# Self attention: the steps of a group reordered from narrow to wide to narrow, and the halves of the maxima with them

### What is the reference?

```python
q = q.reshape(B, T, NH, HS).transpose(0, 2, 1, 3)      # B 2, T 1024, NH 16, HS 16; k and v alike
att = jnp.einsum('bhqd,bhkd->bhqk', q, k) * scale
att = jnp.where(causal[None, None], att, jnp.float32(-jnp.inf))
att = jax.nn.softmax(att, axis=-1)
y = jnp.einsum('bhqk,bhkd->bhqd', att, v)
...
return y @ Wo + bo
```

### Which lines change?

The steps of a group, written as their query columns, were 512, 384, 256, 128, 512, 384, 256, 128, 512, 512, 512, 512 and are now 128, 256, 384, 512, 512, 512, 512, 512, 512, 384, 256, 128. The diagonal steps are now steps 0 to 3 and 8 to 11 of a group in place of 0 to 7, and the cut of the future follows. The halves of the maxima are the same 24 in another order: by steps of the group beside which they run, their key columns were (384,512), (512,128), (512,256), (512,384), (512,512), (512,128), (512,256), (512,384), (512,512), (128,256), (384,512), (128,256) and are now (384,128), (512,128), (512,256), (512,384), (512,512), (512,512), (512,384), (512,256), (512,128), (512,256), (384,256), (512,128). No instruction is added or removed.

```diff
-STEPS = [(qc, kb) for qc in range(S // CT) for kb in [*range(qc * CB, (qc + 1) * CB), *range(qc * CB)]]
+STEPS = [(0, kb) for kb in reversed(range(CB))] + [(1, kb) for kb in range(QB)]
 NST = len(STEPS)
...
-NDIAG = S // P
-assert all(kb * P >= qc * CT for qc, kb in STEPS[:NDIAG])
+DIAGONAL = [k for k, (qc, kb) in enumerate(STEPS) if kb * P >= qc * CT]
+NDIAG = len(DIAGONAL)
...
-HALVES = [(hp, qb, k0, min(CT, (qb + 1) * P - k0)) for c in range(S // CT) for hp in range(HPAIR)
-          for qb in range(CB * c, CB * c + CB) for k0 in range(0, (qb + 1) * P, CT)]
+HALVES = [(hp, qb, 0, (qb + 1) * P) for hp, qb in ((0, 3), (0, 1), (0, 2), (1, 1), (1, 3), (0, 0), (1, 2), (1, 0))]
+HALVES += [(hp, qb, k0, min(CT, (qb + 1) * P - k0)) for hp, order in enumerate((range(CB, QB), reversed(range(CB, QB)))) for qb in order for k0 in (0, CT)]
...
             for g in range(NG):
-                for k in range(NDIAG):
+                for k in DIAGONAL:
                     cut_future(g, k)
...
-                if k < NDIAG and (part == 1 or n == P):
-                    pe.wait_ge(cut_ready, g * (NDIAG * GH) + (k * GH + GH))
+                if k in DIAGONAL and (part == 1 or n == P):
+                    pe.wait_ge(cut_ready, (g * NDIAG + DIAGONAL.index(k) + 1) * GH)
```

### Where does the old version spend its time?

How to read it: one execution, slowest core, us unless ns; L and a number is a source line. 1 busy time by engine, 2 the same in 40 slices (tenths; PEclk the granted TensorE clock), 3 DMA queues, 4 the chain that set the end, 5 groups by cost and what they waited for, 6 DMA issues and landing times.

```text
span 921.7 us, 16936 instructions
## 1 busy us (share of the span) xinstructions
PE 842.6 (91%) x5970; PEld 535.3 (58%) x5971; DVE 532.7 (58%) x852; ACT 479.6 (52%) x1223; POOL 308.5 (33%) x734
## 2 busy tenths in 40 slices
PE   3999999999999988699999999988789969999995
PEld 2544444444444336455574655654678858888884
DVE  5648778877887302545556555562345746666661
ACT  1322466776677762266536446441226246676762
POOL 7350223422342220975535445450003400000077
PEclk9999999999999977799999999998899989999998
DMA  8632410221120007500000000000000565687134
GB/s 233 217 104 91 163 46 28 70 71 45 30 70 4 3 1 250 173 1 2 1 1 1 1 1 1 2 1 1 1 1 35 199 230 183 228 278 264 50 104 154
DMA packets 50025, 76.87 MB, mean 83 GB/s; under 512 B 6752, under 2 KB 36512, under 8 KB 49952
## 3 DMA queue, kind: packets, MB, share of 16 engines
q1 hardware_dynamic: 36384, 58.99, 19.6%
q10 hardware_dynamic: 12032, 12.72, 4.1%
q0 software_dynamic: 1536, 4.20, 1.4%
HBM read 52.95 MB, written 22.68 MB: 82 GB/s over the span
## 4 chain that ended last, share of the span: by engine, by line
PE 73%; ACT 9%; DVE 6%; POOL 5%; issue 3%; DMA 1%; SPq 1%; ACTq 0%; DVEq 0%; POOLq 0%
PE ps L961 64%; ACT probs L768 4%; PE ps L1228 3%; POOL xn_all L680 2%; PE ps L968 2%; ACT px L821 2%; POOL expert_rows_in L671 1%; POOL x_all L687 1%; PE ps L1057 1%; PE ps L1399 1%; DVE nmx L1582 1%; DVE nmax L1514 1%; DVE stats L1443 1%; ACT osb L773 1%; DMA x_all<-x_dram 1%
## 5 line engine op out<-in xcount | busy, mean ns | idle before, releaser
L1514 DVE TENSOR_REDUCE nmax<-ps 128x2 f32<-128x1024 f32 (+1 forms) x192 | 178.2, 955 | 53.6 <-PE ps L961 49.8
L768 ACT ACTIVATE probs<-ps 128x512 f32<-128x512 f32 (+3 forms) x384 | 167.9, 490 | 76.4 <-PE ps L961 73.8
L821 ACT ACTIVATE px<-ps,nmx 128x154 f32<-128x154 f32 x256 | 96.2, 388 | 94.5 <-DVE nmx L1582 94.5
L610 POOL TENSOR_SCALAR_AFFINE_SELECT probs<-probs 128x128 f32<-128x128 f32 x256 | 73.2, 294 | 201.3 <-ACT probs L768 197.6
L651 POOL TENSOR_SCALAR px<-px,rsx 128x128 f32<-128x128 f32 x256 | 91.4, 378 | 112.4 <-DVE rsx L1598 112.1
L961 PE MATMUL ps<-probs,vp 128*32 128x256 f32 (+3 forms) x1536 | 105.9, 349 | 4.3 <-ACT osb L773 3.0
L1773 DVE TENSOR_TENSOR wgu_l<-wgu,wgu_h 128x2048 fp32r<-128x2048 f32 x31 | 71.1, 2292 | 64.2 <-ACT wgu_h L885 64.2
L961 PE MATMUL ps<-qst,kst 50*128 50x512 f32 (+3 forms) x384 | 86.8, 448 | 8.1 <-ACT probs L768 5.8
L961 PEld LDWEIGHTS ps<-qst,kst 50*128 50x128 f32 x384 | 36.6, 186 | 72.0 <-ACT probs L768 65.3
L680 POOL DMA_INDIRECT xn_all<-expert_rows_out,pos x16 | 22.9, 1432 | 157.0 <-DMA expert_rows_out<-yo 152.4
L885 ACT CAST wgu_h<-wgu 128x2048 fp32r x31 | 59.1, 1906 | 30.5 <-issue 25.0
(11 more groups left out here) (208 smaller groups left out, 1505.3 us busy)
## 6 DMA issues: line engine op xcount, KB each, us to landing
wgu<-wgu_dram SPq DMA_DIRECT2D x16, 1024.0 KB, 5.6
wdn<-wdn_dram SPq DMA_DIRECT2D x16, 512.0 KB, 6.7
qk_parts<-qp SPq DMA_DIRECT2D x8, 512.0 KB, 4.9
qst<-qk_parts SPq DMA_DIRECT2D x32, 128.0 KB, 2.6
kst<-qk_parts SPq DMA_DIRECT2D x32, 128.0 KB, 2.7
qk_parts<-qp ACTq DMA_DIRECT2D x8, 512.0 KB, 4.3
expert_rows_in<-zeros SPq DMA_DIRECT2D x31, 128.0 KB, 3.6
expert_rows_out<-yo ACTq DMA_DIRECT2D x31, 128.0 KB, 1.9
```

The source lines that it names most:

```text
L610: pool.affine_select(out=t, in_=t, compare_op=ALU.is_ge, fill=0.0, base=0, pattern=[[1, P]], channel_multiplier=-1).then_inc(cut_ready, 1)
L768: act.activation(probs[:, v % P_SLOTS, 0:n], ps[:, 4 + v % S_SLOTS, 0:n], ACT.Exp, scale=SELF_SCALE).then_inc(p_ready, 1)
L821: ins = act.activation(px[:, s, i, 0:SK], ps[:, bank + i % 2, i // 2 * SK:i // 2 * SK + SK], ACT.Exp, bias=nmx[:, s, i:i + 1], accum_out=s ...
L1514: dve.tensor_reduce(dst, ps[:, slot:slot + 2, 0:n], AX.X, ALU.max, negate=True).then_inc(m_taken, 1)
```

### What were the times without the change?

| | |
|---|---|
| median of three runs | 929.41 us |
| the profiled execution: own time | 923.52 us |
| its span | 921.7 us |
| mean granted TensorE clock | 0.965 |
| TensorE matmul busy | 842.6 us (91%) |
| VectorE busy | 532.7 us (58%) |
| ScalarE busy | 479.6 us (52%) |
| GpSimd busy | 308.5 us (33%) |

### Faster or slower?

Run time went up by 0.73%.

| | before | after |
|---|---|---|
| median device time, 20 runs each | 928.53 us | 930.67 us |
| lowest and highest | 917.71 and 948.53 us | 924.25 and 932.69 us |
| ratio after to before, 95% interval | | 1.0073, 1.0045 to 1.0101 |
| the profiled execution: own time, span | 923.52, 921.7 us | 924.25, 922.5 us |
| its mean granted TensorE clock | 0.965 | 0.954 |

The change made the kernel slower by 0.73%, not faster. The interval compares the less disturbed runs alone, and that leaves out the kernel before's own runs at a low clock; over all runs the medians differ by 2.1 us (ratio 1.0023, 0.990 to 1.007 by resampling them) and the means by 0.9 us the other way.

A forecast was written before the change was run, and what follows sets the result against it. The prediction took TensorE to bound the groups, busy 103.96 of 109 us. From 929.4 us it took 4.4 us for idle time in full groups and 1.2 us for the last group's clock: 923.8, said as 924 us, range 912 to 937.

The forecast's parts named there:

- Half of TensorE's idle time in the full groups is won, 4.4 us: Seven full groups: better pairing of halves with steps wins half of TensorE's 1.26 us idle a group, 0.63 us each.
- The last group may keep the clock longer: Last group, without halves: wide steps moved to the middle, so more run before the clock falls; a third of 3.5 us, 1.2 us.
- The strongest way to the other side: Eight group boundaries: two 128-column steps can't hide the output's copy and GpSimd's cut; about 0.9 us wait each, about 936 us.

### Why the prediction missed: full groups gained, the clock took it back

**The main cause.** Two effects nearly cancel. At equal clock the new order is 6.6 us faster; but it makes TensorE's clock fall more often, by 23 us of half clock more per run, and that costs 7.7 us. Both numbers come from the runs. In 46 runs of the kernel before and 30 of the change, all timed beside these experiments or for the result, the mean granted clock gives the time spent at half clock, 2 x (1 - clock) x span; its mean is 75.3 us before and 98.7 us after. One line fitted to spans against half clock, with one slope and a level for each kernel, has a slope of 0.33 us per us, and levels of 901.3 us before and 894.7 us after. The mean spans are 926.0 and 927.2 us: 6.6 us won, 23.4 x 0.33 = 7.7 us lost. The traces show most of the gain directly: from the last output copy of the first group to that of the seventh, at full clock but for 0.4 us of the change, before took 183.49 us and the change 177.63 us, 5.9 us less. Without the ten runs of the kernel before at a clock of 0.950 or less the slope is 0.30, and the same fit gives 5.3 us won and 9.8 us lost: the clock outweighs the gain either way, and by how much depends on which runs count. Not one of the 30 runs of the change had a clock above 0.954; 36 of the 46 before had 0.955 or more. The experiment that holds the clock by matmuls without a reader turns the sign: with 21 of them in either kernel the new order took 929.88 us and the old one 933.37 us (ratio 0.9963, 0.9939 to 0.9991). The same fit over these 22 runs has the new order 8.1 us lower at equal clock.

**"Half of TensorE's idle time in the full groups is won, 4.4 us": the gain came and was somewhat larger, and its waits were partly others.** A full group went from 30.72 to 29.85 us, 0.87 us in place of the predicted 0.63 us, and TensorE's idle time in one group from 1.37 to 0.61 us. The idle time per group had been understated too: 109 us hold 3.5 groups and not four. The prediction blamed VectorE, which falls behind where narrow steps carry large halves, and let the waits at the output's copy stay. The waits of TensorE in four full groups (us in total, times, longest), three rows before and the only one after, say otherwise:

```profile
PE ps L961 <- ACT probs L768: 2.1, 8, 0.3
PE ps L961 <- DVE nmax L1514: 1.2, 4, 0.3
PE ps L961 <- ACT osb L773: 1.1, 4, 0.3
```

```profile
PE ps L1058 <- DVE nmax L1515: 1.3, 4, 0.3
```

The waits that ScalarE ended, on exponentials and on the output's copy, are gone (3.2 us); the one that VectorE ended stayed. With the steps reordered and the halves left in the old order a full group took 30.43 us, so a third of the gain (0.29 us) is the steps, and the halves paired with them give the other two thirds (0.59 us). That kernel shows what the pairing does: in two of its groups the waits on ScalarE were down to 0.2 us already, and those on VectorE stood at 1.7 us, against 1.3 us in four groups of the change. So the pairing is worth what it was thought to be worth once the steps are in the new order.

**The step that failed: the clock entered the sum only as a gain, in the last group (1.2 us), and not at all in the first.** In its place the runs showed 23 us more of half clock, which cost 7.7 us by the fit above. In the first group the clock fell to 0.5 at about 105 us in both traces of the change, for 17.1 and 20.5 us; in the trace of before it stayed at 1.0 there. That group's second output copy came 6.2 us later (140.92 instead of 134.74 us). With six matmuls without a reader added in its first three steps the clock stayed at 1.0, and the copy came at 137.11 us, 4.15 us earlier than in the unaltered change of the same session (141.26 us), though TensorE had more to do. The median was 924.62 us in place of 926.94 us, a difference within the spread of ten runs each.

What sets this fall off stays open. With the first group back in its old order of steps the clock still fell at 106.3 us; with the old halves and the new steps it fell at 105.3 us. Either part was enough in one trace each. TensorE's busy time does not sort these traces. In the change it was busy for 3.14 of 4.30 us from the first scores on, with 0.76 us idle until VectorE had taken a maximum; before it was busy for 4.00 of 4.70 us, with 512 columns in a scores matmul in place of 128. But with the old halves and the new steps it was busy for 2.92 of the 3.30 us ahead of the fall, a larger share than before, and the clock fell all the same.

**"The last group may keep the clock longer": the two traces of the change contradict it.** The fall came at 318.2 us, not at 327.7 us, and in the second trace of the change at 319.5 us for 44.3 us. There the last group took 36.17 us, in the first trace 30.47 us, and before 30.73 us. In the kernel whose first group kept the old steps, and whose last group is that of the change, the clock held throughout and the group took 25.96 us. So the clock decides the time of this group; the trace of before had 14.5 us of half clock in it, and the 4.8 us between the two can't be put down to the order. With 15 matmuls without a reader, which held the clock in both orders, the last group took 34.89 us in the new and 34.35 us in the old order, so no gain of the order shows there.

**The strongest way to the other side had the direction and part of the place, and the wrong mechanism.** It expected a wait of about 0.9 us at every boundary, from the output's copy and the cut between two steps of 128 columns. At full clock no such wait came; TensorE's longest idle time at a boundary of a full group was 0.32 us, ahead of the output's transposition. These are the rows at such a boundary after, around the copy:

```profile
228.65 0.33 PE L962 MATMUL ps<-qst,kst 50*128 50x128 f32 x2
...
229.58 0.33 PE L962 MATMUL ps<-qst,kst 50*128 50x128 f32 x2
...
230.46 0.58 ACT L774 COPY osb<-ps 128x512 f32<-128x512 f32 x1
...
232.28 0.66 PE L1058 MATMUL ps<-ident,osb 128*128 128x128 f32 x4 [0.32 <-DVE nmax L1515]
```

But behind the first group the boundary is where the clock fell. Behind that group and ahead of 340 us the six traces of kernels with the new steps hold seven falls, and each begins between 0.9 us ahead of an output copy at a boundary and 2.2 us behind it (-0.9, -0.4, 0.6, 1.5, 1.8, 2.2, 2.2 us), within or right behind the steps of 256, 128, 128 and 256 columns. A pair of scores matmuls of 128 columns is busy 0.33 us, one of 512 columns 0.50 us, and TensorE was busy for 9.37 of the 9.80 us ahead of the fall at 229.4 us. Most such boundaries pass without a fall. The six traces hold 35 of them with halves beside, and three falls, none in the two traces of the change. At the boundary ahead of the last group, which has no halves, four of the five traces without added matmuls there fell. That narrow steps standing together are the trigger is a reading that fits all seven falls, but not a sufficient condition, and no run spread the narrow steps out again at the boundaries alone, so it is not shown.

The price of the half clock is measured in two groups that are full otherwise. In the new order with 21 added matmuls 20.5 us of half clock made a group 38.12 instead of 29.84 us long, and with the new steps and the old halves 20.4 us made one 38.61 instead of 30.43 us long: 0.40 us per us in both. The Trainium skill ("TensorE: Matmul & The Clock Gate", "HAM oscillation — how this bites in real kernels") counts a penalty of half the throttled time. Here it was 0.40 in a full group and 0.33 over all runs, whose half clock lies in other stages too, so the measurement is to be used. Waits for ScalarE or VectorE do not explain the 0.40: TensorE was busy for 20.47 of the 20.5 us in the first of these groups. Its matmuls do not take twice as long at half clock. A part of the values took 1.08 in place of 0.64 us, 1.69 times as long, and from these two rows one would estimate a cost of 1 - 0.64 / 1.08 = 0.41 us per us.

### What carries over to other kernels?

When an order packs the narrow work together, look at the granted clock before counting the waits that are won: here 6.6 us of real gain at equal clock was worth nothing because the clock was down for 23 us more per run. Whether the narrow work is what brings it down is not shown here. Compare kernels at equal clock (span against time at half clock, over all runs), and hold the clock in both by a few matmuls without a reader to see what an order is worth by itself. Where the clock falls, added matmuls can shorten a stretch (by 4.15 us in the first group here); where it stays up they only cost (4.8 us in the same place of the old order).

### What did the runs show of the hardware that was not expected?

- The clock fell without a long idle time of TensorE before it: at 229.4 us in one trace it had been busy 9.37 of the 9.80 us before, with scores matmuls of 128 to 256 columns toward the end; the longest idle time ahead of a fall in the first group of the change was 0.76 us.
- It also stayed at 0.5 while TensorE was busy throughout: 22.94 of 23.00 us in the last group of the second trace of the change.
- A matmul does not take twice as long at half clock: a part of the values 1.08 instead of 0.64 us, the transposition of the output 1.12 instead of 0.66 us.
- The same kernel's last group took 30.47 us in one execution and 36.17 us in another, with about 17 and 36 us of half clock in it; with this lottery in it, differences below 1% need tens of runs.
